# Selective scan: GpSimd makes the product of state and C row for five of sixteen states, with C rows loaded by DMA

## The chip, the cores and the metric

The kernel runs on the eight cores of one Trainium2 chip. Each core works alone on its own part of the output (one quarter of one of two batch elements), with no exchange between cores; the layers ahead of the last are computed by every core for its whole batch element. The metric is the device time of the slowest core in microseconds.

A core has five engines that the texts name: TensorE (PE; its weight loads stand apart as PEld), VectorE (DVE), ScalarE (ACT), GpSimd (POOL) and SyncE (SP, which here only issues DMAs and waits). They run side by side and wait for one another by semaphores.

## The reference, cut to what matters

The network has four layers. The change lies in layer 1, a Mamba layer: a selective scan over L = 4096 tokens with 256 inner channels and 16 states per channel.

```python
delta = softplus(einsum('blr,dr->bld', dt, dt_proj_w) + dt_proj_b)
A = -exp(A_log)
dA = exp(delta[..., None] * A)
dBu = delta[..., None] * B_ssm[:, :, None, :] * xc[..., None]
def step(h, inp):
    dA_t, dBu_t, C_t = inp
    h = dA_t * h + dBu_t
    y = einsum('bdn,bn->bd', h, C_t)          # sum over the 16 states
    return h, y
y = ys + xc * D
y = y * silu(z)
```

`B_ssm` and `C_ssm` are, for each token, one row of 16 numbers each, the same for all 256 channels. They come out of a projection of `xc` (8 + 16 + 16 rows).

## The kernel before, in words

`selective_scan` (L2309) handles the tokens in 8 chunks of 512 (`CPI`, `CH`). Channels lie on the 128 partitions, in two halves (`NHF`). Within a chunk it goes through the 16 states one after another; a global step g = 16 c + n stands for state n of chunk c. A step is this:

- ScalarE: `decays` (L2523), for each half, decay = exp(delta * a), 128x512, into a PSUM ring of three (`A_RING`), so that the decay of one half-step may start once the scan three half-steps back has ended. `keep` (L2530) copies the scan's last column into `state`.
- GpSimd: the drive (L2572), dx times the B row of state n, 128x1024 for both halves, into an SBUF ring of four (`U_RING`). The drive of step g waits until both scans of step g - 4 have ended. Once per chunk `times_x` (L2558) makes dx for the next chunk.
- VectorE: `scan` (L2619), once for each half, with the decay from PSUM and the drive from SBUF; `weigh` (L2625), the product of the state with the C row, 128x1024, with h from SBUF and the C row from PSUM, into the SBUF ring `hc` of three (`HC_RING`). The order by hand is: scan of half 0 of step g, weigh of step g - 1, scan of half 1 of step g.
- TensorE: `spread_c` (L2430), a matmul with a one-hot matrix that spreads the C row of a step over the 128 partitions into one PSUM bank (`C_RING` is 1), and then four matmul instructions with the identity (L2463), which add hc to `y_ps` over the 16 states. The C row of step g + 1 is asked for ahead of the sums of step g.

The B rows reach the partitions by another way. ScalarE copies the projection's rows to SBUF (`copy_rows`), SyncE stores the B rows in DRAM (`store`, L2364), and loads them four at a time with a zero stride over the partitions (`load`, L2370), 1024 KB each, into a ring of two (`B_RING`). A load waits until the drives of the group that it overwrites are done.

Between the steps the projections for the next two chunks are worked off. The table `AT` (L2241) gives each part a slot, and `in_gap` (L2346) issues it there on its engine: slot 2n lies after the scan of half 0 of step n, slot 2n + 1 after that of half 1. On VectorE these are `low_rows` (slot 6), `round_off` (L2599, slot 15), `log_error` (L2603, slot 16), `add_error` (L2608, slot 17), `make_delta` (L2613, slot 20), `make_x` (L2583, slot 24) and `make_gate` (slot 26). `finish` (L2632) closes the chunk before after step 1: two instructions that read `y_ps` and two (L2641) that multiply y by the gate. L2603, L2608, L2613, L2583 and L2641 have two SBUF tensors as inputs; L2599 has one SBUF tensor and two numbers.

Each stage of the network is a block of its own: all engines end one before the next begins, and SyncE clears the stage's semaphores.

Of the kernel before, what the change touches and what calls it, by code (L numbers as in the profile page):

```python
# [17 lines left out]
F32 = mybir.dt.float32  # L18
# [3 lines left out]
ALU = mybir.AluOpType  # L22
# [3 lines left out]
P = 128  # L26
# [5 lines left out]
CH = 512  # L32
# [11 lines left out]
DIN, NST, DTR, NCONV = 256, 16, 8, 4  # L44
# [2183 lines left out]
NHF = DIN // P  # L2228
# [5 lines left out]
A_RING, U_RING, H_RING, HC_RING, C_RING, B_RING, B_GROUP = 3, 4, 4, 3, 1, 2, 4  # L2234
X_RING = 3
KEEP_LAG = 2
TAIL_AT = (25, 26, 27)
TAKE_AT = 2

# [69 lines left out]
def selective_scan(nc, k, X, XN, w_conv, w_z, w_x, w_dt, w_out, cols, a, one, pick, dbl):  # L2309
# [3 lines left out]
    with ExitStack() as c_:  # L2313
# [5 lines left out]
        half_bias = m.sb("ss_half_bias", [P, NHF])  # L2319
        mag, em, ln1, err, relu = (m.sb(f"ss_{n}", [P, NHF, CH]) for n in ("mag", "em", "ln1", "err", "relu"))  # L2320
        b_row = m.sb("ss_b_row", [P, B_RING, B_GROUP, CH])
        rows_dram = nc.dram_tensor("ss_rows_dram", [2, NST, CH], F32)
        drive = m.sb("ss_drive", [P, U_RING, NHF, CH])
        h, hc = m.sb("ss_h", [P, H_RING, NHF, CH]), m.sb("ss_hc", [P, HC_RING, NHF, CH])
        state = m.sb("ss_state", [P, NST, NHF])
# [2 lines left out]
        xz_ps = dt_ps = work_ps  # L2328
        c_ps, y_ps = m.ps("ss_c_ps", [P, C_RING, CH]), m.ps("ss_y_ps", [P, NHF, CH])
        names = ("x_ready", "z_ready", "x_read", "z_read", "x_made", "z_made", "halved", "rows_ready", "rows_copied", "rows_low", "dt_ready", "mag_done", "em_done",  # L2330
                 "ln_done", "relued", "err_done", "delta_done", "dx_done", "rows_stored", "b_loaded0", "b_loaded1", "c_ready", "decayed", "driven",
                 "scanned", "kept", "weighed", "summed", "y_done", "gated", "out_ready", "added", "reset")
        S = {n: m.sem(f"ss_{n}") for n in names}
        b_loaded = (S["b_loaded0"], S["b_loaded1"])
        block = c_.enter_context(nc.Block())
        TAP = NCONV - 1

        def tokens(c, shift=0, size=CH):
            return ds(c * CH - shift, size)

        def need(eng, sem, count):

            if count > 0:
                eng.wait_ge(S[sem], count)
# [15 lines left out]
        @block.sync  # L2360
        def _(sp):
            groups = NST // B_GROUP

            def store(c):  # L2364

                sp.wait_ge(S["rows_copied"], 2 * c + 2)
                sp.dma_start(rows_dram.ap()[c % 2, :, :], rows[DTR:DTR + NST, :]).then_inc(S["rows_stored"], 16)
                sp.wait_ge(S["rows_stored"], 16 * (c + 1))

            def load(c, group):  # L2370

                need(sp, "driven", (c * groups + group - B_RING + 1) * B_GROUP)
                spread = bass.AP(tensor=rows_dram, offset=((c % 2) * NST + group * B_GROUP) * CH, ap=[[0, P], [1, B_GROUP * CH]])
                sp.dma_start(b_row[:, group % B_RING, :, :].rearrange("p n t -> p (n t)"), spread)\
                  .then_inc(b_loaded[group % B_RING], 16)

            store(0)
            for group in range(B_RING):
                load(0, group)
            for c in range(CPI):  # L2380
                for group in range(B_RING, groups):
                    load(c, group)
                if c + 1 < CPI:
                    store(c + 1)
                    for group in range(B_RING):
                        load(c + 1, group)
            for sem in b_loaded:
                sp.wait_ge(sem, 16 * CPI * groups // B_RING)

        @block.tensor  # L2390
        def _(pe):
            def project_x(n, tap):

                def step(c):
                    shift = TAP - tap
                    o = shift if c == 0 else 0
                    if n == 0 and tap == TAP:
                        need(pe, "relued", NHF * c)
                    mm = pe.matmul(xz_ps[:, n, o:CH], w_conv[:, tap, n * P:(n + 1) * P], XN[:, tokens(c, shift - o, CH - o)],
                                   start=(tap == TAP), stop=(tap == 0), skip_group_check=True)  # L2400
                    if tap == 0:
                        mm.then_inc(S["x_ready"], 1)
                return step

            def project_z(n):
                def step(c):
                    pe.wait_ge(S["x_read"], NHF * c + n + 1)
                    pe.matmul(xz_ps[:, n, :], w_z[:, n * P:(n + 1) * P], XN[:, tokens(c)], start=True, stop=True).then_inc(S["z_ready"], 1)
                return step

            def project_rows(c):

                pe.wait_ge(S["z_made"], c + 1)
                need(pe, "added", c - 2)
                pe.wait_ge(S["x_made"], c + 1)
                for n in range(NHF):
                    mm = pe.matmul(dt_ps[0:NROW, 0, :], w_x[:, n, :], xc[:, c % X_RING, n, :], start=(n == 0), stop=(n == NHF - 1))
                mm.then_inc(S["rows_ready"], 1)

            def project_dt(c):  # L2420
                pe.wait_ge(S["rows_copied"], 2 * c + 2)
                pe.wait_ge(S["rows_low"], c + 1)
                for n in (1, 0):
                    pe.matmul(dt_ps[:, n, :], w_dt[:, n * P:(n + 1) * P], rows[0:DTR, :], start=True, stop=True).then_inc(S["dt_ready"], 1)

            stage_a = [(AT["x"][n] + TAP - tap, project_x(n, tap)) for n in range(NHF) for tap in range(TAP, -1, -1)]
            stage_a += [(AT["z"][n], project_z(n)) for n in range(NHF)]
            stage_b = [(AT["rows"], project_rows), (AT["dt"], project_dt)]

            def spread_c(g):  # L2430

                need(pe, "weighed", g - C_RING + 1)
                pe.matmul(c_ps[:, g % C_RING, :], pick[:, g % NST, :], dbl[:, g // NST % 2, :], start=True, stop=True)\  # L2433
                    .then_inc(S["c_ready"], 1)

            def tail(c, part):

                if part == 0:
                    need(pe, "z_made", min(c + 4, CPI))
                    need(pe, "relued", NHF * min(c + 3, CPI))  # L2440
                    need(pe, "added", c)
                    pe.matmul(dt_ps[:, 0, :], k["ident"][:, :], X[:, tokens(c)], start=True, stop=False, skip_group_check=True)
                else:
                    if part == 1:
                        pe.wait_ge(S["gated"], NHF * (c + 1))
                    mm = pe.matmul(dt_ps[:, 0, :], w_out[:, part - 1, :], y[:, part - 1, :], start=False, stop=(part == NHF), skip_group_check=True)
                    if part == NHF:
                        mm.then_inc(S["out_ready"], 1)

            in_front(stage_a, stage_b)  # L2450
            for g in range(C_RING):
                spread_c(g)
            for c in range(CPI):
                for n in range(NST):
                    g = c * NST + n
                    if g + C_RING < CPI * NST:
                        spread_c(g + C_RING)

                    if n == 0:
                        need(pe, "y_done", NHF * c)  # L2460
                    pe.wait_ge(S["weighed"], g + 1)
                    for half in range(NHF):
                        mm = pe.matmul(y_ps[:, half, :], k["ident"][:, :], hc[:, g % HC_RING, half, :], start=(n == 0), stop=(n == NST - 1),  # L2463
                                       skip_group_check=True)
                    mm.then_inc(S["summed"], 1)
                    for slot in (2 * n, 2 * n + 1):
                        in_gap(stage_a, stage_b, c, slot)
                        if c and slot in TAIL_AT:
                            tail(c - 1, TAIL_AT.index(slot))
            for part in range(NHF + 1):  # L2470
                tail(CPI - 1, part)
# [85 lines left out]
        def _(pool):  # L2557
            def times_x(c):  # L2558
                pool.wait_ge(S["delta_done"], 2 * c + 2)
                pool.tensor_tensor(dx[:, c % 2, :, :], delta[:, c % 2, :, :], xc[:, c % X_RING, :, :], ALU.mult).then_inc(S["dx_done"], 1)  # L2560

            times_x(0)
            for g in range(CPI * NST):
                c, n = g // NST, g % NST
                if n == 0:
                    pool.wait_ge(S["dx_done"], c + 1)
# [10 lines left out]
        def _(dve):  # L2577
# [45 lines left out]
                                       state[:, g % NST, half:half + 1], ALU.mult, ALU.add).then_inc(S["scanned"], 1)  # L2623

            def weigh(g):  # L2625
                dve.wait_ge(S["scanned"], NHF * (g + 1))
                dve.wait_ge(S["c_ready"], g + 1)
                need(dve, "summed", g - HC_RING + 1)
                row = c_ps[:, g % C_RING, :].unsqueeze(1).to_broadcast([P, NHF, CH])
                dve.tensor_tensor(hc[:, g % HC_RING, :, :], h[:, g % H_RING, :, :], row, ALU.mult).then_inc(S["weighed"], 1)  # L2630

            def finish(c):  # L2632
# [13 lines left out]
            for c in range(CPI):  # L2646
                for n in range(NST):
                    g = c * NST + n
                    dve.wait_ge(S["driven"], g + 1)

                    need(dve, "weighed", g - H_RING + 1)
                    need(dve, "kept", g - H_RING + 1)
                    scan(g, 0)
                    in_gap(stage_a, stage_b, c, 2 * n)
# [95 lines left out]
```

## Time and profile before

| | us |
|---|---|
| median of 3 runs | 2869.76 (2860.58 to 2981.41) |
| profiled execution | 2850.93 |
| its span on the slowest core (core 3) | 2849.3 |
| spans of the eight cores | 2818.0 to 2849.3 |
| VectorE busy, whole span | 2086.0 (73%) |
| TensorE busy, whole span | 2438.4 (86%) |
| GpSimd busy, whole span | 885.8 (31%) |
| first and last start of a scan (L2622) | 482.9 and 1030.1 |
| one product of VectorE with the C row (L2630), mean | 1.197, 128 of them |
| one drive on GpSimd (L2572), mean | 2.428, 128 of them |

The shares of the whole span average over six different stages. The change touches one of them alone, from about 482 to 1037 us of the span, so its busy times and waits are read from that stretch. Rows of the order of time give the start of an instruction in us from the start of the span, its length, and in brackets how long its engine was idle before it and what ended that.

### The profile page before, as it was taken

Reading aid. Unit: us, or ns where it says so; the run is one execution under the profiler, and the core shown is the slowest. Engines: PE = TensorE matmul, PEld = TensorE weight load, DVE = VectorE, ACT = ScalarE, POOL = GpSimd, SP = SyncE. Lnnn points to the kernel's source line nnn. Section 1 sums busy time; section 2 is a strip of 40 time slices with the busy share of each in tenths; the row PEclk is TensorE's granted clock in tenths of the full one; section 3 lists DMA queues with packets and bytes.
Section 4 is the critical chain, followed back from the end, with each engine's and each line's share of the span. In section 5 each row is a group of like instructions: output and inputs, shape, how many; then the busy total and the mean of one; then the engine's idle time right before and its main releaser. Section 6 shows DMA issues by size and latency. Waiting matters only on the chain. (4 is left out here: it accounts for less than half of the span.)

```text
span 2849.3 us, 39024 instructions; the slowest of 8 cores (2818.0 to 2849.3 us)
## 1 busy us (share of the span) xinstructions
PE 2438.4 (86%) x13313; PEld 1296.7 (46%) x13313; DVE 2086.0 (73%) x3734; ACT 1469.2 (52%) x2611; POOL 885.8 (31%) x707
## 2 busy tenths in 40 slices
PE   5989956777777778999978789999999999977798
PEld 3767722233233236677746433333333333323565
DVE  6767765999999976666556567878888887646443
ACT  4867734455554443344530224556666667634564
POOL 3133223565565642455654420000000000012442
PEclk9999977999998898999989857999999999988899
DMA  3000001111111100000000250001001000024552
GB/s 105 2 2 2 2 24 45 60 60 60 60 60 60 75 1 0 1 1 1 1 9 1 38 140 27 16 6 42 16 5 47 12 5 5 22 71 152 172 154 62
DMA packets 55576, 115.41 MB, mean 41 GB/s; under 512 B 10364, under 2 KB 38372, under 8 KB 49700
## 3 DMA queue, kind: packets, MB, share of 16 engines
q1 hardware_dynamic: 54660, 102.24, 12.0%
q0 software_dynamic: 720, 10.68, 1.0%
q8 instruction: 108, 1.77, 0.3%
q14 instruction: 88, 0.72, 0.1%
HBM read 86.49 MB, written 23.00 MB: 38 GB/s over the span
## 5 line engine op out<-in xcount | busy, mean ns | idle before, releaser
L829 DVE TENSOR_REDUCE l3s_part_max<-l3s_max_ps 128x1 f32<-128x512 f32 (+3 forms) x1152 | 674.1, 639 | 197.8 <-PE l3s_max_ps L723 132.0
L813 ACT ACTIVATE l3s_weights<-l3s_exp_ps 128x1024 f32<-128x1024 f32 (+1 forms) x576 | 517.9, 952 | 384.6 <-PE l3s_exp_ps L695 237.9
L2572 POOL TENSOR_TENSOR ss_drive<-ss_dx,ss_b_row 128x1024 f32<-128x1024 f32 x128 | 310.6, 2428 | 211.2 <-DVE ss_h L2622 211.0
L2527 ACT ACTIVATE ss_decay<-ss_delta,mb_a 128x512 f32<-128x512 f32 x256 | 176.9, 692 | 272.9 <-DVE ss_h L2622 272.9
L2622 DVE TENSOR_TENSOR_SCAN ss_h<-ss_decay,ss_state,ss_drive 128x512 f32<-128x512 f32 x256 | 315.3, 1265 | 0.0
L746 PE MATMUL l3s_out_ps<-l3s_weights,l_v_all 128*32 128x512 f32 (+3 forms) x2304 | 307.7, 597 | 0.0
L2463 PE MATMUL ss_y_ps<-ss_hc,ident 128*128 128x512 f32 x512 | 275.9, 666 | 14.0 <-DVE ss_y L2637 13.9
L601 POOL TENSOR_TENSOR l_part<-l_q,l_k 128x512 f32<-128x512 f32 x8 | 10.2, 1270 | 848.4 <-DMA l_k<-l_ctx 848.4
L723 PE MATMUL l3s_max_ps<-l_k,l_q 48*128 48x512 f32 (+3 forms) x576 | 202.8, 513 | 43.0 <-DMA l_k<-l_part 22.2
L1063 POOL TENSOR_TENSOR l2s_low<-l2s_full,l2s_high 128x512 fp32r<-128x512 f32 (+2 forms) x144 | 171.9, 1196 | 185.1 <-ACT l2s_high L1036 168.6
L723 PE MATMUL l3s_max_ps<-l_part 48*128 48x512 f32 (+3 forms) x576 | 182.9, 462 | 16.3 <-DVE l3s_part_max L829 11.2
L723 PEld LDWEIGHTS l3s_max_ps<-l_k,l_q 48*128 48x128 f32 x576 | 89.7, 206 | 209.6 <-DVE l3s_part_max L829 161.9
L1035 ACT ACTIVATE l2s_full<-l2s_exp_ps 128x512 f32<-128x512 f32 (+2 forms) x144 | 81.1, 563 | 194.9 <-PE l2s_exp_ps L982 144.0
L2433 PE MATMUL ss_c_ps<-mb_dbl,mb_pick 104*128 104x512 f32 x128 | 72.0, 562 | 124.0 <-DVE ss_hc L2630 123.8
L2128 ACT ACTIVATE na_prob<-na_neg,na_low 128x330 f32<-128x330 f32 x256 | 143.7, 563 | 62.8 <-DVE na_low L2184 62.8
L1085 DVE TENSOR_REDUCE l2s_part_max<-l2s_max_ps 128x1 f32<-128x512 f32 (+2 forms) x144 | 92.0, 645 | 101.9 <-PE l2s_max_ps L955 90.4
L2184 DVE CUSTOM_DVE_ANT_0 na_neg<-na_s_ps,na_table 128x330 f32<-128x330 f32 x256 | 113.1, 499 | 67.9 <-PE na_s_ps L2056 67.7
L723 PEld LDWEIGHTS l3s_max_ps<-l_part 48*128 48x128 f32 x576 | 78.5, 185 | 182.1 <-DVE l3s_part_max L829 157.2
L1866 DVE TENSOR_TENSOR lf_w_low<-lf_w_ps,lf_w_high 128x512 bf16<-128x512 f32 x128 | 86.5, 690 | 99.4 <-ACT lf_w_high L1854 99.3
L2630 DVE TENSOR_TENSOR ss_hc<-ss_h,ss_c_ps 128x1024 f32<-128x1024 f32 x128 | 153.2, 1197 | 1.4 <-issue 1.1
L2463 PEld LDWEIGHTS ss_y_ps<-ss_hc,ident 128*128 128x128 f32 x512 | 105.5, 208 | 97.7 <-issue 73.9
L1783 PE MATMUL lf_w_ps<-lf_toep,lf_u 128*128 128x512 f32 x384 | 131.8, 459 | 16.3 <-DMA lf_u<-stu_u_freq 12.0
(381 smaller groups left out, 4726.2 us busy)
## 6 DMA issues: line engine op xcount, KB each, us to landing
ss_b_row<-ss_rows_dram SPq DMA_DIRECT2D x32, 1024.0 KB, 5.5
stu_toep_raw<-stu_spectra SPq DMA_DIRECT2D x128, 136.0 KB, 3.2
l_qk<-l_part POOLq DMA_DIRECT2D x4, 2048.0 KB, 15.3
stu_u_freq<-ot_u_hat SPq DMA_DIRECT2D x32, 256.0 KB, 4.0
lf_u<-stu_u_freq SPq DMA_DIRECT2D x32, 256.0 KB, 3.1
l_ctx<-l3s_out SPq DMA_DIRECT2D x128, 34.0 KB
l_part<-l_qk SPq DMA_DIRECT2D x32, 128.0 KB
na_raw<-L_raw SPq DMA_DIRECT2D x2, 1232.0 KB
```

The source lines that it names most:

```text
L723: mm = pe.matmul(max_ps[:, g % M_RING, 0:width], q[p % 2][r:r + QROWS, (SB * s + t) * P:(SB * s + t + 1) * P], kk[p % 2][u][r:r + QROWS, c ...
L746: mm = pe.matmul(out_ps[r:r + 32, q0:CH], v_all[:, at:at + 32], weights[:, e % PW_RING, u, q0:CH], start=(j < 2), stop=(j >= SB * s + SB - ...
L813: act.activation(weights[:, e % PW_RING, :, q0:CH], exp_ps[:, e % E_RING, :, q0:CH], ACT.Exp, scale=scale)\
L829: dve.tensor_reduce(part_max[:, u, t, ck:ck + 1], max_ps[:, g % M_RING, 0:width], AX, ALU.max).then_inc(reduced, 1)
L1063: pool.tensor_tensor(low[:, g % L2_W, q0:CH], full[:, g % L2_W, q0:CH], high[:, g % L2_W, q0:CH].bitcast(F32), ALU.subtract).then_inc(low_ ...
L1783: mm = pe.matmul(w_ps[:, g % W_BANKS, :], u[:, un, f, par, :], toep[tn][:, s % T_RING, :, late:late + OWN_R * NK], start=(un + tn == 0), s ...
L2128: act.activation(prob[:, g % PROB_RING, :], neg[:, h, :], ACT.Exp, scale=-1.0, bias=low[:, h:h + 1], accum_out=total[:, t % RING, h:h + 1] ...
L2463: mm = pe.matmul(y_ps[:, half, :], k["ident"][:, :], hc[:, g % HC_RING, half, :], start=(n == 0), stop=(n == NST - 1), skip_group_check=True)
L2527: act.activation(decay[:, s % A_RING, :], delta[:, g // NST % 2, half, :], ACT.Exp, scale=a[:, half, g % NST:g % NST + 1])\
L2572: pool.tensor_tensor(drive[:, g % U_RING, :, :], dx[:, c % 2, :, :], row, ALU.mult).then_inc(S["driven"], 1)
L2622: dve.tensor_tensor_scan(h[:, g % H_RING, half, :], decay[:, s % A_RING, :], drive[:, g % U_RING, half, :], state[:, g % NST, half:half + ...
L2630: dve.tensor_tensor(hc[:, g % HC_RING, :, :], h[:, g % H_RING, :, :], row, ALU.mult).then_inc(S["weighed"], 1)
```

## The change

For the states 2, 5, 8, 11 and 14 of each chunk (`BY_POOL`) the product of h and the C row is made by GpSimd and not by VectorE; the other eleven stay. VectorE still reads its C rows from PSUM; GpSimd's come from DRAM: the store now holds the C rows too (32 rows of 2 KB, not 16), and SyncE loads each of the five rows, spread over the partitions (256 KB), into an SBUF ring of two. On TensorE `spread_c` is left out for the five states. On GpSimd the product of step g - 4 stands in the queue just ahead of the drive of step g. Waits for a product ask for the engine that makes it.

```diff
+BY_POOL = (2, 5, 8, 11, 14)
+CROW_RING = 2
...
+        c_row = m.sb("ss_c_row", [P, CROW_RING, CH])
+        rows_dram = nc.dram_tensor("ss_rows_dram", [2, 2 * NST, CH], F32)
...
+        def pool_before(g):
+            return g // NST * len(BY_POOL) + sum(n < g % NST for n in BY_POOL)
+        def dve_before(g):
+            return g - pool_before(g)
+        def wait_weighed(eng, g):
+            if g >= 0:
+                if g % NST in BY_POOL:
+                    eng.wait_ge(S["pool_weighed"], pool_before(g + 1))
+                else:
+                    eng.wait_ge(S["weighed"], dve_before(g + 1))
...
# SyncE
-                sp.dma_start(rows_dram.ap()[c % 2, :, :], rows[DTR:DTR + NST, :]).then_inc(S["rows_stored"], 16)
+                sp.dma_start(rows_dram.ap()[c % 2, :, :], rows[DTR:DTR + 2 * NST, :]).then_inc(S["rows_stored"], 16)
...
+            def load_c(i):
+                c, n = i // len(BY_POOL), BY_POOL[i % len(BY_POOL)]
+                need(sp, "pool_weighed", i - CROW_RING + 1)
+                spread = bass.AP(tensor=rows_dram, offset=((c % 2) * 2 * NST + NST + n) * CH, ap=[[0, P], [1, CH]])
+                sp.dma_start(c_row[:, i % CROW_RING, :], spread).then_inc(c_loaded[i % CROW_RING], 16)
+            def load_c_before(g):
+                for i in range(CPI * len(BY_POOL)):
+                    c, n = i // len(BY_POOL), BY_POOL[i % len(BY_POOL)]
+                    if g - B_GROUP <= c * NST + n < g:
+                        load_c(i)
             store(0)
             for group in range(B_RING):
                 load(0, group)
+            load_c_before(B_GROUP)
             for c in range(CPI):
                 for group in range(B_RING, groups):
                     load(c, group)
+                    load_c_before(c * NST + group * B_GROUP)
                 if c + 1 < CPI:
                     store(c + 1)
+                load_c_before((c + 1) * NST)
+                if c + 1 < CPI:
                     for group in range(B_RING):
                         load(c + 1, group)
+                        if group == 0:
+                            load_c_before((c + 1) * NST + B_GROUP)
...
# TensorE
             def spread_c(g):
-                need(pe, "weighed", g - C_RING + 1)
+                need(pe, "weighed", dve_before(g))
...
-                    if g + C_RING < CPI * NST:
-                        spread_c(g + C_RING)
+                    if g + 1 < CPI * NST and (g + 1) % NST not in BY_POOL:
+                        spread_c(g + 1)
...
-                    pe.wait_ge(S["weighed"], g + 1)
+                    wait_weighed(pe, g)
...
# GpSimd
+            def weigh(g):
+                i = pool_before(g)
+                pool.wait_ge(S["scanned"], NHF * (g + 1))
+                pool.wait_ge(c_loaded[i % CROW_RING], 16 * (i // CROW_RING + 1))
+                need(pool, "summed", g - HC_RING + 1)
+                row = c_row[:, i % CROW_RING, :].unsqueeze(1).to_broadcast([P, NHF, CH])
+                pool.tensor_tensor(hc[:, g % HC_RING, :, :], h[:, g % H_RING, :, :], row, ALU.mult).then_inc(S["pool_weighed"], 1)
             times_x(0)
-            for g in range(CPI * NST):
+            for g in range(CPI * NST + U_RING):
+                if g >= U_RING and (g - U_RING) % NST in BY_POOL:
+                    weigh(g - U_RING)
+                if g >= CPI * NST:
+                    continue
...
# VectorE
             def weigh(g):
+                if g % NST in BY_POOL:
+                    return
                 dve.wait_ge(S["scanned"], NHF * (g + 1))
-                dve.wait_ge(S["c_ready"], g + 1)
+                dve.wait_ge(S["c_ready"], dve_before(g + 1))
...
-                    need(dve, "weighed", g - H_RING + 1)
+                    wait_weighed(dve, g - H_RING)
```

## Rows read from the trace of the kernel before

**Rows 1.** Busy time by stretch: stretch, its us, engine busy (x instructions), PEclk, DMA, GB/s.

```profile
482.00:1031.00 549.00, 412.82 (x850) 161.59 (x851) 540.97 (x459) 267.68 (x493) 326.80 (x133) 0.91 0.16 58
```

**Rows 2.** One line's instructions, seven lines of VectorE: min/median/max ns, first and last start.

```profile
L2622 DVE TENSOR_TENSOR_SCAN ss_h<-ss_decay,ss_state,ss_drive x256: 1249/1269/1278, 482.9 to 1030.1; 128x512 f32<-128x512 f32 x128
...
L2630 DVE TENSOR_TENSOR ss_hc<-ss_h,ss_c_ps x128: 1185/1193/1222, 486.4 to 1031.4; 128x1024 f32<-128x1024 f32 x128
...
L2603 DVE TENSOR_TENSOR ss_err<-ss_em,ss_err x8: 1227/2182/2186, 469.8 to 939.8; 128x1024 f32<-128x1024 f32 x8
...
L2608 DVE TENSOR_TENSOR ss_relu<-ss_relu,ss_err x8: 1190/1194/1226, 471.1 to 944.2; 128x1024 f32<-128x1024 f32 x8
...
L2613 DVE TENSOR_TENSOR ss_delta<-ss_relu,ss_ln x8: 1225/2418/2423, 472.4 to 950.0; 128x1024 f32<-128x1024 f32 x8
...
L2583 DVE SCALAR_TENSOR_TENSOR ss_xc<-ss_tanh_x,ss_half_x x8: 1225/2420/3033, 455.2 to 887.5; 128x1024 f32<-128x1024 f32 x8
...
L2641 DVE SCALAR_TENSOR_TENSOR ss_y<-ss_y,ss_gate x16: 677/682/1762, 558.5 to 1036.7; 128x512 f32<-128x512 f32 x16
```

**Rows 3.** Waits, 482 to 1031 (VectorE), 470 to 1045 (SyncE): us in total, times, longest.

```profile
DVE mb_dbl L2593 <- ACT ss_rows L2501: 6.1, 7, 2.0
...
SPq L2374 <- POOL ss_drive L2572: 417.6, 23, 21.2
```

**Rows 4.** Groups on GpSimd, 470 to 1045: busy us, mean ns | idle before, releaser.

```profile
L2572 POOL TENSOR_TENSOR ss_drive<-ss_dx,ss_b_row 128x1024 f32<-128x1024 f32 x128 | 310.6, 2428 | 211.2 <-DVE ss_h L2622 211.0
L2560 POOL TENSOR_TENSOR ss_dx<-ss_delta,ss_xc 128x1024 f32<-128x1024 f32 x8 | 24.8, 3094 | 34.9 <-DVE ss_delta L2613 34.9
```

**Rows 5.** Groups of ScalarE and TensorE in that stage, same columns.

```profile
L2527 ACT ACTIVATE ss_decay<-ss_delta,mb_a 128x512 f32<-128x512 f32 x256 | 176.9, 692 | 272.9 <-DVE ss_h L2622 272.9
...
L2433 PE MATMUL ss_c_ps<-mb_dbl,mb_pick 104*128 104x512 f32 x128 | 72.0, 562 | 124.0 <-DVE ss_hc L2630 123.8
```

**Rows 6.** Order of time on VectorE, two chunk ends and parts of a chunk.

```profile
698.88 1.38 DVE L2637 SCALAR_TENSOR_TENSOR ss_y<-ss_xc,mb_cols,ss_y_ps 128x512 f32<-128x512 f32 x2
...
724.77 0.67 DVE L2599 TENSOR_SCALAR ss_err<-ss_em 128x1024 f32<-128x1024 f32 x1
...
730.97 1.19 DVE L2608 TENSOR_TENSOR ss_relu<-ss_relu,ss_err 128x1024 f32<-128x1024 f32 x1
...
734.39 2.45 DVE L2622 TENSOR_TENSOR_SCAN ss_h<-ss_decay,ss_state,ss_drive 128x512 f32<-128x512 f32 x2
736.76 2.42 DVE L2613 TENSOR_TENSOR ss_delta<-ss_relu,ss_ln 128x1024 f32<-128x1024 f32 x1
...
740.23 2.45 DVE L2622 TENSOR_TENSOR_SCAN ss_h<-ss_decay,ss_state,ss_drive 128x512 f32<-128x512 f32 x2
742.60 1.19 DVE L2630 TENSOR_TENSOR ss_hc<-ss_h,ss_c_ps 128x1024 f32<-128x1024 f32 x1
743.71 2.45 DVE L2622 TENSOR_TENSOR_SCAN ss_h<-ss_decay,ss_state,ss_drive 128x512 f32<-128x512 f32 x2
...
769.49 1.38 DVE L2637 SCALAR_TENSOR_TENSOR ss_y<-ss_xc,mb_cols,ss_y_ps 128x512 f32<-128x512 f32 x2
```

**Rows 7.** Order of time on GpSimd in the same chunk.

```profile
731.19 3.19 POOL L2572 TENSOR_TENSOR ss_drive<-ss_dx,ss_b_row 128x1024 f32<-128x1024 f32 x1 [3.55 <-DVE ss_h L2622]
735.75 2.35 POOL L2572 TENSOR_TENSOR ss_drive<-ss_dx,ss_b_row 128x1024 f32<-128x1024 f32 x1 [1.36 <-DVE ss_h L2622]
...
745.07 2.35 POOL L2572 TENSOR_TENSOR ss_drive<-ss_dx,ss_b_row 128x1024 f32<-128x1024 f32 x1 [1.12 <-DVE ss_h L2622]
747.38 3.34 POOL L2560 TENSOR_TENSOR ss_dx<-ss_delta,ss_xc 128x1024 f32<-128x1024 f32 x1
```

**Rows 8.** DMA issues, 470 to 1045: KB each, median us to landing.

```profile
ss_b_row<-ss_rows_dram SPq DMA_DIRECT2D x30, 1024.0 KB, 5.3
ss_rows_dram<-ss_rows SPq DMA_DIRECT2D x7, 32.0 KB, 5.4
```

More of the change, by code:

```diff
@@ L2321, in selective_scan @@
         b_row = m.sb("ss_b_row", [P, B_RING, B_GROUP, CH])
-        rows_dram = nc.dram_tensor("ss_rows_dram", [2, NST, CH], F32)
+        c_row = m.sb("ss_c_row", [P, CROW_RING, CH])
+        rows_dram = nc.dram_tensor("ss_rows_dram", [2, 2 * NST, CH], F32)
         drive = m.sb("ss_drive", [P, U_RING, NHF, CH])
@@ L2330, in selective_scan @@
         names = ("x_ready", "z_ready", "x_read", "z_read", "x_made", "z_made", "halved", "rows_ready", "rows_copied", "rows_low", "dt_ready", "mag_done", "em_done",
-                 "ln_done", "relued", "err_done", "delta_done", "dx_done", "rows_stored", "b_loaded0", "b_loaded1", "c_ready", "decayed", "driven",
-                 "scanned", "kept", "weighed", "summed", "y_done", "gated", "out_ready", "added", "reset")
+                 "ln_done", "relued", "err_done", "delta_done", "dx_done", "rows_stored", "b_loaded0", "b_loaded1", "c_loaded0", "c_loaded1", "c_ready", "decayed", "driven",
+                 "scanned", "kept", "weighed", "pool_weighed", "summed", "y_done", "gated", "out_ready", "added", "reset")
         S = {n: m.sem(f"ss_{n}") for n in names}
         b_loaded = (S["b_loaded0"], S["b_loaded1"])
+        c_loaded = (S["c_loaded0"], S["c_loaded1"])
         block = c_.enter_context(nc.Block())
         TAP = NCONV - 1
+        def pool_before(g):
[8 more added lines that the diff above has]
+                    eng.wait_ge(S["weighed"], dve_before(g + 1))
         def tokens(c, shift=0, size=CH):
@@ L2372, in load @@
                 need(sp, "driven", (c * groups + group - B_RING + 1) * B_GROUP)
-                spread = bass.AP(tensor=rows_dram, offset=((c % 2) * NST + group * B_GROUP) * CH, ap=[[0, P], [1, B_GROUP * CH]])
+                spread = bass.AP(tensor=rows_dram, offset=((c % 2) * 2 * NST + group * B_GROUP) * CH, ap=[[0, P], [1, B_GROUP * CH]])
                 sp.dma_start(b_row[:, group % B_RING, :, :].rearrange("p n t -> p (n t)"), spread)\
                   .then_inc(b_loaded[group % B_RING], 16)
+            def load_c(i):
[8 more added lines that the diff above has]
+                        load_c(i)
             store(0)
@@ L2382, in _ @@
                     load(c, group)
+                    load_c_before(c * NST + group * B_GROUP)
                 if c + 1 < CPI:
                     store(c + 1)
+                load_c_before((c + 1) * NST)
+                if c + 1 < CPI:
                     for group in range(B_RING):
                         load(c + 1, group)
+                        if group == 0:
+                            load_c_before((c + 1) * NST + B_GROUP)
             for sem in b_loaded:
                 sp.wait_ge(sem, 16 * CPI * groups // B_RING)
+            for n, sem in enumerate(c_loaded):
+                sp.wait_ge(sem, 16 * ((CPI * len(BY_POOL) + CROW_RING - 1 - n) // CROW_RING))
         @block.tensor
@@ L2430, in spread_c @@
             def spread_c(g):
-                need(pe, "weighed", g - C_RING + 1)
-                pe.matmul(c_ps[:, g % C_RING, :], pick[:, g % NST, :], dbl[:, g // NST % 2, :], start=True, stop=True)\
+                need(pe, "weighed", dve_before(g))
+                pe.matmul(c_ps[:, 0, :], pick[:, g % NST, :], dbl[:, g // NST % 2, :], start=True, stop=True)\
                     .then_inc(S["c_ready"], 1)
@@ L2450, in _ @@
             in_front(stage_a, stage_b)
-            for g in range(C_RING):
-                spread_c(g)
+            spread_c(0)
             for c in range(CPI):
@@ L2625, in weigh @@
             def weigh(g):
+                if g % NST in BY_POOL:
+                    return
                 dve.wait_ge(S["scanned"], NHF * (g + 1))
-                dve.wait_ge(S["c_ready"], g + 1)
+                dve.wait_ge(S["c_ready"], dve_before(g + 1))
                 need(dve, "summed", g - HC_RING + 1)
-                row = c_ps[:, g % C_RING, :].unsqueeze(1).to_broadcast([P, NHF, CH])
+                row = c_ps[:, 0, :].unsqueeze(1).to_broadcast([P, NHF, CH])
                 dve.tensor_tensor(hc[:, g % HC_RING, :, :], h[:, g % H_RING, :, :], row, ALU.mult).then_inc(S["weighed"], 1)
```

## The prediction

> **What bounds the kernel now.** I read the busy time by stretch first. In the scan's stage [rows 1] VectorE is busy 540.97 of 549.00 us, GpSimd 326.80, ScalarE 267.68; TensorE's 412.82 counts pipelined matmuls and shows no queue by itself. So VectorE sets the length. Its instructions [rows 2] are 256 scans (median 1269 ns) and 128 products with the C row (1193 ns); the others belong to the chunk's projections. The waits [rows 3] say the same from the other side: in these 549 us VectorE waits 6.1 us for the copied rows (seven times) and for nothing else worth counting, while GpSimd sits idle 211.2 us before its products [rows 4] and ScalarE 272.9 us before its decays [rows 5], both until a scan ends. Last I read one stretch in order of time [rows 6]: from scan pair to scan pair is 743.71 - 740.23 = 3.48 us, and from the start of the product to the next scan 743.71 - 742.60 = **1.11 us**. This pitch, not the 1.19 us of duration (neighbours overlap by 0.08), is what a product costs on the path. A whole chunk lasts 769.49 - 698.88 = 70.61 us there.
>
> **The change, part by part.** *Removed from VectorE:* 5 products in each of 8 chunks, 40 x 1.11 = **44.4 us**, all on the path.
>
> *Added on GpSimd:* 40 products of the same form as the drive's (a 128x1024 tile by a row that is spread over both halves). The drive's mean is 2428 ns [rows 4]; in line behind one another two instructions start 747.38 - 745.07 = 2.31 us apart [rows 7]. I take 2.31 us: 40 x 2.31 = 92 us, beside VectorE's work. The cover is GpSimd's idle time. Per chunk it then runs 16 drives, 5 products and one dx: 22 x 2.31 = 50.8 us, and a chunk of VectorE will last about 66 us (below), so 15 us are left. The cover is thin in places: over three steps with one moved product, GpSimd needs 4 x 2.31 = 9.24 us and VectorE 2 x 3.48 + 2.37 = 9.33. It keeps up, with its queue full. A drive may come late by this: it is released when the scan four steps back ends and is needed three steps later, some 9.3 us; with a product ahead of it and one instruction of backlog it takes 3 x 2.31 = 6.9 us. Cost 0. If the backlog were two instructions more, VectorE would wait for it.
>
> *The port that both engines read through.* VectorE's instructions with two SBUF tensors have two lengths in rows 2: 1227 or 2182 ns (L2603), 1225 or 2418 (L2613), 1225 or 2420 (L2583), 682 or 1762 (L2641, one of each pair). L2613 begins at 736.76 [rows 6], one microsecond into a drive (735.75, 2.35 long [rows 7]), and ends a normal length after that drive does. In turn the drive at 731.19 takes 3.19 us because L2608 (730.97) was first. One instruction at a time has the way. Scans and products, whose other input is in PSUM, keep within 1278 and 1222 ns whatever GpSimd does. Today these waits are 0.96 + 1.19 + 1.20 + 1.08 = 4.4 us per chunk. I laid out a chunk after the change: t = 0 where its first scan begins, 1.19 per scan, 1.11 per product that stays, the projections' instructions at their lengths in rows 2, and a wait for the GpSimd instruction under way put in each time. The scans of steps 0 to 15 then end at 3.5, 7.0, 14.0, 17.6, 21.1, 24.6, 27.0, 30.5, 37.9, 41.4, 47.0, 50.5, 55.2, 59.8, 63.3 and 65.7 us; after the end of step n GpSimd runs the product of n, if it is one of the five, and the drive of n + 4. The moved product of step 5 starts at 24.6 and the drive behind it at 26.9; the next drive, released at 27.0, runs from 29.2 to 31.55. L2599 (round-off), which today slips in just ahead of GpSimd at 724.77 and takes 0.67, comes at 30.5 and waits **1.05 us**. L2603 then waits 1.12, L2613 1.05, L2583 1.12, L2641 1.0, as today; L2608 comes when GpSimd has just run dry, and waits 0, as today. So 5.3 us instead of 4.4 per chunk. Bounds: 0 (all find the way free: 4.4 us per chunk gained) and a full 2.31 us for each of the seven (rival 1). I take the layout's value, near to what rows 2 show: in the 7 chunks with projections about 7 x 1.0 = **7 us** lost.
>
> The Trainium skill ("SBUF — State Buffer", Who interferes with whom) has a rule on this: a VectorE instruction with two SBUF inputs contends with a GpSimd instruction that reads SBUF, and whichever starts first holds the shared pair for its whole length. By it every microsecond added on GpSimd is one in which VectorE may be shut out, which speaks against the change; the sum would be that of rival 1 if each met a fresh instruction. The trace agrees on the lock (2.42 us for L2613 in rows 6).
>
> *TensorE:* 40 C row matmuls fall away (562 ns mean [rows 5]), hidden, worth 0. The sums of a moved state wait for GpSimd: 2.4 us after its scans end without backlog, where VectorE's own product ends 1.19 + 1.11 = 2.3 us after; with backlog 4.6. Behind that wait in TensorE's queue stand the projections and the C row two steps on. Today its idle time before a C row is 124.0 us until a product frees the bank [rows 5]. A late row would cost VectorE 0 to 2 us each; I take 0, since at steps 2 and 11 no conv taps follow, and at 5 and 8 VectorE has projection work before it needs that row.
>
> *ScalarE:* with a product gone VectorE runs four scans in a row. A decay takes 692 ns [rows 5] and is released three scans ahead, so 2.4 us with two scans between; the steps of the projections lie in between. Bounds 0 and 1.1 us a place (the saved time itself); I take 0.
>
> *SyncE and DMA:* 40 loads of 256 KB and a store of 64 instead of 32 KB stand in SyncE's queue. Today it waits 417.6 us for drives [rows 3], and a 1024 KB load lands in 5.3 us [rows 8]; DMA is 0.16 busy. New is that the load for step 14 waits for GpSimd's product of step 8 (41.3 in the layout), and behind it stands the next chunk's first B load, which could go at drive 11 (34.4). It lands by about 48, and its drive starts at 58.6. Cost 0; the cover is 10 us. The doubled store: 0 (the 32 KB one lands in 5.4 us), seven times at most one more microsecond, off the path.
>
> Three semaphores more to clear: under 0.3 us.
>
> *Sum:* 44.4 - 7 = 37 us less. The chunk: 70.6 - 5.5 + 1 = 66 us. The profiled execution took 2850.93 us (span 2849.3), so 2814 by its own time. It lies 19 us under the median of the runs shown (2869.76); the two runs that agree with it are 2860.58 and 2869.76, and the mean of these three is 2860. I put the forecast there: 2860 - 37 = **2823 us**, 1.3% less.
>
> **Rivals.** *1. The port (slower).* Place: the seven two-input or wide VectorE instructions of each chunk (L2599, L2603, L2608, L2613, L2583, two L2641). Price: a full GpSimd instruction each, 7 x 2.31 = 16.2 us instead of 4.4, so 7 x 11.8 = 83 us, less 44 = +39: **2899 us**. It decides from a mean wait of (4.4 + 5.5) / 7 = 1.4 us each, and is slower beyond it. For it: GpSimd's queue will be full in most steps. Against: the waits shown end within 1.2 us, because GpSimd's instruction starts at a scan's end and VectorE comes one scan (1.19) later. Half of it, some 42 us, would eat the gain: 2858.
>
> *2. GpSimd on the path.* If each moved product stood on the path, 40 x 2.31 - 44.4 = +48: **2908 us**. For it: 2.35 us for such a product [rows 7] against 1.19. Against: 15 us of slack per chunk; it would take (66 - 6.4) / 22 = 2.7 us per instruction, with 6.4 us for VectorE's turns at the port, and only instructions held up by VectorE show more in rows 7. The Trainium skill ("GPSIMD Engine Reference", Engine selection) advises VectorE for elementwise work, GpSimd being about twice as slow with two inputs; the trace agrees (2.35 / 1.19 = 1.97), and by that rule alone the result would be this rival's.
>
> *3. A new wait takes the place of the product* (late C row, late decay): up to 1.11 us at each of the 40 places, so nothing is gained: **2860 us**. Against: the idle times of rows 4 and 5.
>
> *4. More than the sum:* lock waits of today vanish as phases shift, 7 x 4.4 = 31 us more: 2860 - 44 - 31 = **2785 us**.
>
> **How the numbers follow.** Forecast 0.69 (gain 25 to 48), rival 1 in full 0.06 and half 0.10, rival 2 0.02, rival 3 0.08, rival 4 0.05. 2% is 57 us, about what a measurement of this kernel can tell from no change, and the largest product gain is 44. Faster by over 2%: rival 4 and 0.03 of the forecast by scatter of 10 us (as between the runs shown), 0.08; slower by over 2%: both slow rivals at their worst, 0.04; within: 0.88. Range: down to 2860 - 48 less 10 of scatter, 2802; up to the cases without gain, 2864. Outside lie rival 1 in full, rivals 2 and 4 and some scatter.
>
> **What would show it.** In the changed profile: VectorE's product 88 times at 1.19 us; GpSimd's at 2.3 to 2.5 us, 40 times; a chunk of about 66 us; L2599's counterpart stretched from 0.67 to about 1.7 us; no VectorE wait on a drive, a C row or a decay above a few us. I am wrong if two-input instructions stretch to over 3 us, if VectorE's waits for GpSimd appear, or if GpSimd's product takes over 2.7 us.

## The result and the profile after

The changed kernel takes 2819.84 us (median of four runs, 2803.44 to 2829.38), the kernel before 2865.69 in the same comparison; the ratio is 0.9855 with an interval of 0.9814 to 0.9895, some 41 us less. In some executions the cores of one die ran at a lower clock and took some per cent longer; the ratios leave these out, the medians don't. A second comparison, with more rounds, gave 0.9891 (0.9855 to 0.9926), some 31 us less. The forecast was 2823 us and 37 us less. The change's own stage gained **28 us**, not 37: one wait that the prediction named and priced at zero came true.

The stage first. One line's instructions, the scan on VectorE: min/median/max in ns, first and last start.

```profile
L2674 DVE TENSOR_TENSOR_SCAN ss_h<-ss_decay,ss_state,ss_drive x256: 1247/1259/1284, 486.3 to 1005.7; 128x512 f32<-128x512 f32 x128
```

From first to last scan these are 519.4 us, against 1030.1 - 482.9 = 547.2 before [rows 2]. Before, every core has 547; after, they lie between 515.9 and 519.5, mean 518.4. This length differs by at most 4 us from core to core, in most kernels by less than 1, while the part behind the last scan, which the change does not touch, takes 1801 us in the profiled execution before and 1812 and 1797 in two of the changed kernel (means over the cores). So the stage is what the experiments are read by.

Busy time in that stretch (columns as in rows 1):

```profile
486.30:1005.70 519.40, 403.59 (x806) 158.54 (x807) 501.65 (x419) 265.98 (x492) 423.15 (x173) 0.89 0.24 82
```

VectorE still has the most work, but it is now 18 us short of full, where it lacked 8 in rows 1; GpSimd went from 60% to 81%. The groups on VectorE in the stretch (busy us, mean ns of one | idle before, releaser):

```profile
L2684 DVE TENSOR_TENSOR ss_hc<-ss_h,ss_c_ps 128x1024 f32<-128x1024 f32 x87 | 104.2, 1198 | 9.1 <-issue 8.7 <-DVE ss_h L2674 0.4
L2695 DVE SCALAR_TENSOR_TENSOR ss_y<-ss_y,ss_gate 128x512 f32<-128x512 f32 x14 | 17.1, 1258 | 0.0
L2655 DVE TENSOR_TENSOR ss_err<-ss_em,ss_err 128x1024 f32<-128x1024 f32 x7 | 15.2, 2170 | 0.0
L2665 DVE TENSOR_TENSOR ss_delta<-ss_relu,ss_ln 128x1024 f32<-128x1024 f32 x7 | 15.0, 2144 | 0.0
L2635 DVE SCALAR_TENSOR_TENSOR ss_xc<-ss_tanh_x,ss_half_x 128x1024 f32<-128x1024 f32 x6 | 14.5, 2418 | 0.0
L2651 DVE TENSOR_SCALAR ss_err<-ss_em 128x1024 f32<-128x1024 f32 x7 | 13.2, 1884 | 0.0
...
L2645 DVE TENSOR_TENSOR mb_dbl<-ss_work_ps,mb_dbl 40x512 fp32r<-40x512 f32 x7 | 4.8, 684 | 7.8 <-ACT ss_rows L2541 7.8
```

and on GpSimd:

```profile
L2624 POOL TENSOR_TENSOR ss_drive<-ss_dx,ss_b_row 128x1024 f32<-128x1024 f32 x126 | 311.7, 2492 | 15.9 <-DVE ss_h L2674 15.3
L2608 POOL TENSOR_TENSOR ss_hc<-ss_h,ss_c_row 128x1024 f32<-128x1024 f32 x40 | 100.3, 2508 | 80.4 <-DVE ss_h L2674 80.3
```

The two-input instructions kept about their lengths of before [rows 2], L2665 alone being 0.27 us shorter, but round-off (L2651, L2599 before) went from 0.67 to 1.88 us: that is the lock that the layout had put there. New is the first line's idle time. Under "issue" the profile finds no releaser; rows in order of time show whose it is. VectorE at a chunk's end and through the next chunk:

```profile
678.10 4.80 DVE L2674 TENSOR_TENSOR_SCAN ss_h<-ss_decay,ss_state,ss_drive 128x512 f32<-128x512 f32 x4
684.63 1.22 DVE L2684 TENSOR_TENSOR ss_hc<-ss_h,ss_c_ps 128x1024 f32<-128x1024 f32 x1 [1.73 <-issue]
...
690.44 1.38 DVE L2691 SCALAR_TENSOR_TENSOR ss_y<-ss_xc,mb_cols,ss_y_ps 128x512 f32<-128x512 f32 x2
...
714.53 1.88 DVE L2651 TENSOR_SCALAR ss_err<-ss_em 128x1024 f32<-128x1024 f32 x1
...
721.95 1.19 DVE L2660 TENSOR_TENSOR ss_relu<-ss_relu,ss_err 128x1024 f32<-128x1024 f32 x1
...
758.67 1.38 DVE L2691 SCALAR_TENSOR_TENSOR ss_y<-ss_xc,mb_cols,ss_y_ps 128x512 f32<-128x512 f32 x2
```

GpSimd beside it:

```profile
708.86 2.36 POOL L2608 TENSOR_TENSOR ss_hc<-ss_h,ss_c_row 128x1024 f32<-128x1024 f32 x1 [1.06 <-DVE ss_h L2674]
711.18 7.44 POOL L2624 TENSOR_TENSOR ss_drive<-ss_dx,ss_b_row 128x1024 f32<-128x1024 f32 x3
722.10 3.24 POOL L2608 TENSOR_TENSOR ss_hc<-ss_h,ss_c_row 128x1024 f32<-128x1024 f32 x1 [3.49 <-DVE ss_h L2674]
```

and TensorE at the chunk's end:

```profile
674.76 0.80 PE L2474 MATMUL ss_c_ps<-mb_dbl,mb_pick 104*128 104x512 f32 x1 [3.92 <-DVE ss_hc L2684]
675.35 3.62 PE L2503 MATMUL ss_y_ps<-ss_hc,ident 128*128 128x512 f32 x4
678.76 1.91 PE L2483 MATMUL ss_work_ps<-X,ident 128*128 128x512 f32 x2
680.47 2.12 PE L2503 MATMUL ss_y_ps<-ss_hc,ident 128*128 128x512 f32 x4
682.42 1.88 PE L2487 MATMUL ss_work_ps<-ss_y,mb_w_out 128*128 128x512 f32 x4
683.74 0.80 PE L2474 MATMUL ss_c_ps<-mb_dbl,mb_pick 104*128 104x512 f32 x1
```

The chunk lasts 758.67 - 690.44 = 68.2 us, not 66. Four scans stand in one line now (4.80 us), as foreseen, and ScalarE's decays come in time. Behind them, the product of step 15 waits 1.73 us, and it starts at 684.63 when the C row matmul begun at 683.74 is done. That row stood behind the sums of step 12, the output projection's first part, the sums of step 13 and the projection's rest. All of that started late, since TensorE had idled 3.92 us, and ran slowly. Granted clock over these stretches (columns as in rows 1):

```profile
674.70:678.70 4.00, 3.94 (x5) 1.84 (x6) 4.00 (x5) 1.51 (x3) 4.00 (x2) 0.50 0.27 109
678.70:682.40 3.70, 3.70 (x7) 1.58 (x6) 3.70 (x4) 2.15 (x4) 3.40 (x3) 0.70 0.00 0
682.40:684.60 2.20, 2.20 (x7) 1.14 (x6) 0.50 (x1) 0.32 (x2) 2.20 (x2) 1.00 0.00 0
```

At 0.50, that is 1.2 GHz, four sums take 3.62 us; at full clock (2.4 GHz) 1.88.

### The profile page after: what moved, and what is told of

It reads as the page before. It is cut to its first block and busy times, and to the rows that moved or that the text cites. A ratio compares the mean times of both kernels' runs of the same rounds, so it can differ in the third digit from the quotient of the medians.

```text
span 2827.6 us, 38988 instructions; the slowest of 8 cores (2790.4 to 2827.6 us)
## 1 busy us (share of the span) xinstructions
PE 2435.0 (86%) x13273; PEld 1304.0 (46%) x13273; DVE 2048.8 (72%) x3694; ACT 1467.6 (52%) x2611; POOL 983.7 (35%) x747
## 3 DMA queue, kind: packets, MB, share of 16 engines
q8 instruction: 108, 1.77, 0.3%
## 5 line engine op out<-in xcount | busy, mean ns | idle before, releaser
L2624 POOL TENSOR_TENSOR ss_drive<-ss_dx,ss_b_row 128x1024 f32<-128x1024 f32 x128 | 316.4, 2490 | 15.9 <-DVE ss_h L2674 15.3
L1783 PE MATMUL lf_w_ps<-lf_toep,lf_u 128*128 128x512 f32 x384 | 142.6, 491 | 14.7 <-DMA lf_u<-stu_u_freq 12.1
L1768 POOL TENSOR_TENSOR lf_toep<-stu_toep_raw,lf_toep 128x544 fp32r<-128x544 f32 x64 | 86.3, 1349 | 150.9 <-ACT lf_toep L1839 150.9
L955 PE MATMUL l2s_max_ps<-l_k,l_q 128*128 128x512 f32 (+3 forms) x432 | 130.0, 424 | 7.0 <-DVE l2s_part_max L1085 4.2
```

What stands on the lines that cost most here:

```text
L955: mm = pe.matmul(out, left[i][:, rows], right[j][:, cols], start=(n == 0), stop=(n == 2), skip_group_check=True)
L1783: mm = pe.matmul(w_ps[:, g % W_BANKS, :], u[:, un, f, par, :], toep[tn][:, s % T_RING, :, late:late + OWN_R * NK], start=(un + tn == 0), s ...
L2624: pool.tensor_tensor(drive[:, g % U_RING, :, :], dx[:, c % 2, :, :], row, ALU.mult).then_inc(S["driven"], 1)
```

## The experiments

**The C row asked for early.** When the next step's product is GpSimd's, TensorE can spread the row of the step after it at once: VectorE's last product has already freed the bank.

```diff
-                    if g + 1 < CPI * NST and (g + 1) % NST not in BY_POOL:
-                        spread_c(g + 1)
+                    nxt = g + 1 if (g + 1) % NST not in BY_POOL else g + 2
+                    if nxt < CPI * NST and g % NST not in BY_POOL:
+                        spread_c(nxt)
```

Expected:

> TensorE asks for the C row of the step after a moved one as soon as VectorE's last product has freed the bank, ahead of the sums and projections in between; nothing else differs from the changed kernel. Theory A (the product of step 15 waits because its C row stands in TensorE's queue behind the sums of step 13 and the output projection): that wait of 1.1 to 1.8 us at the chunk ends, 8 to 10 us in all, is gone, a middle chunk lasts about 66.5 instead of 68.2 us, and the stage from the first to the last scan takes about 509 instead of 516 to 519 us. Theory B (it waits for a free hc buffer, that is for the sums of step 12): the wait stays and the stage is as long as before this edit, since the C row in front delays the sums. Theory C (it waits for nothing but a fixed cost after four scans in a row): the wait stays.

Measured: ratio 0.9818 (0.9782 to 0.9853), the stage 509.1 to 509.7 us on all cores. VectorE's waits there:

```profile
DVE mb_dbl L2646 <- ACT ss_rows L2542: 5.5, 7, 2.0
DVE ss_y L2692 <- PE ss_y_ps L2504: 2.7, 1, 2.7
DVE ss_hc L2685 <- issue: 1.8, 1, 1.8
```

Of 9.1 us of waits before a product 1.8 are left (one wait), and the stage is 9 us shorter than the mean of the changed kernel's cores. Theory A holds, at its number.

**Four hc buffers**, the rival's own test: `HC_RING` 3 becomes 4.

> The changed kernel with four hc buffers in place of three. Theory A (the product of step 15 waits for its C row): the waits of 1.1 to 1.8 us at the chunk ends stay and the stage takes 516 to 519 us. Theory B (it waits for a free hc buffer): they go, and the stage takes about 509 us.

Measured: 2804.81 us in one run, the stage 519.2 to 519.4 us, and the wait untouched:

```profile
DVE ss_hc L2684 <- issue: 8.7, 5, 1.8
```

Theory B falls: no buffer was missing.

**State 4 in place of 5.**

```diff
-BY_POOL = (2, 5, 8, 11, 14)
+BY_POOL = (2, 4, 8, 11, 14)
```

> States 2, 4, 8, 11, 14 on GpSimd in place of 2, 5, 8, 11, 14. Theory A (round-off L2651 is stretched from 0.67 to 1.7 us because GpSimd is in the middle of a drive, and shuts it out): with the product one step earlier GpSimd has run dry when round-off comes, so it takes 0.67 us again, and a middle chunk is 1.0 to 1.2 us shorter, the stage 7 to 8 us. Theory B (round-off is stretched by something else, say more traffic by DMA): it keeps 1.7 us and the stage its length.

Measured: ratio 0.9786 (0.9752 to 0.9821), the stage 504.9 to 505.1 us. Two groups on VectorE, the products and round-off:

```profile
L2684 DVE TENSOR_TENSOR ss_hc<-ss_h,ss_c_ps 128x1024 f32<-128x1024 f32 x88 | 105.3, 1197 | 4.4 <-DVE ss_h L2674 2.5 <-issue 1.8
...
L2651 DVE TENSOR_SCALAR ss_err<-ss_em 128x1024 f32<-128x1024 f32 x8 | 5.7, 717 | 6.2 <-ACT ss_em L2553 6.2
```

Round-off is back at 0.72 us, so theory A holds for it: (1884 - 717) x 7 = 8.2 us. But the stage gained 13 to 14 us, not 7 to 8. The rest is the C row, whose waits between the first and the last scan shrank from 9.1 to 3.8 us (the 4.4 above count the last product too) though nothing there was edited. The order of time on TensorE at a chunk's end shows why:

```profile
668.03 0.80 PE L2474 MATMUL ss_c_ps<-mb_dbl,mb_pick 104*128 104x512 f32 x1 [3.92 <-DVE ss_hc L2684]
668.62 3.18 PE L2503 MATMUL ss_y_ps<-ss_hc,ident 128*128 128x512 f32 x4
671.64 1.02 PE L2483 MATMUL ss_work_ps<-X,ident 128*128 128x512 f32 x2
```

The idle time is the same 3.92 us, but the two projection matmuls behind the sums already run at full clock (1.02 us, 1.91 with the change), and the sums take 3.18 and not 3.62; the granted clock is 0.60 over 668.0 to 672.0 us. How long TensorE stays at the lower level after the same pause differs from one kernel to the other, and from one chunk end to the next: with state 4 one of them, at 808 us, still has a wait of 1.77 us. Why, the runs don't settle; keeping TensorE busy through the pause was not tried.

**Both edits.**

> C row asked for early and states 2, 4, 8, 11, 14 on GpSimd. Theory A (round-off's lock is a cost of its own, 7 x 1.05 us, and the remaining short waits of 2.5 us for the C row go with the early C row): stage 501 to 503 us, against 509 with the early row alone and 505 with the other state alone. Theory B (the other state shortened the stage only because the C row came in time): stage 505 to 509 us.

Measured: ratio 0.9810 (0.9753 to 0.9866), the stage 501.0 to 501.4 us: theory A.

```profile
L2685 DVE TENSOR_TENSOR ss_hc<-ss_h,ss_c_ps 128x1024 f32<-128x1024 f32 x87 | 104.0, 1195 | 0.2 <-DVE ss_h L2675 0.2
L2696 DVE SCALAR_TENSOR_TENSOR ss_y<-ss_y,ss_gate 128x512 f32<-128x512 f32 x14 | 18.4, 1354 | 0.0
```

No product waits any more. With both edits 547.2 - 501.2 = 46 us are gained, where 40 products at 1.11 us are 44.4: the prediction's first term, free of what the change had charged, and the 1.4 us that products waited in the kernel before.

**The loads alone.** The kernel before, with the larger store and the 40 loads into a tile that nobody reads; each load waits until the load before it into the same buffer has landed.

```diff
+            def load_c(i):
+                c, n = i // len(BY_POOL), BY_POOL[i % len(BY_POOL)]
+                if i >= 2:
+                    sp.wait_ge(c_loaded[i % 2], 16 * (i // 2))
+                ...
+                sp.dma_start(c_row[:, i % 2, :], spread).then_inc(c_loaded[i % 2], 16)
```

> The kernel before, with the C rows stored and the five rows of each chunk loaded as in the change, into a tile that nobody reads; all products stay on VectorE. Theory A (stores and loads lie beside the work): the stage is 547 us as in the kernel before, within 2, and the ratio 1.00. Theory B (they hold up SyncE's queue and so the drives, or the SBUF): VectorE waits for drives, and the stage is 5 us or more longer.

Measured: ratio 1.0002 (0.9980 to 1.0025), the stage 547.0 to 547.3 us. The traffic costs nothing by itself. This run lacks the loads' wait for GpSimd's products; in the changed kernel VectorE never waits for a drive either.

**Each moved product twice.**

```diff
+                pool.tensor_tensor(spare[:, 0, :, :], h[:, g % H_RING, :, :], row, ALU.mult).then_inc(S["spared"], 1)
                 pool.tensor_tensor(hc[:, g % HC_RING, :, :], h[:, g % H_RING, :, :], row, ALU.mult).then_inc(S["pool_weighed"], 1)
```

> GpSimd makes each of the five products of a chunk twice, the first time into a spare tile that nobody reads. Theory A (GpSimd has some 10 us of slack per chunk and no more): 5 x 2.31 = 11.6 us more per chunk use it up; VectorE begins to wait for drives and for the summed products, the stage is 5 to 30 us longer than with the change, and GpSimd is idle under 5% of it. Theory B (GpSimd stays hidden): the stage stays at 516 to 519 us. Theory C (GpSimd is already on the path with each product): the stage is 40 x 2.31 = 92 us longer.

Measured: 2847.89 us in the profiled execution and 2860.42 in another, against 2849.34 before; the stage 561.8 to 565.9 us, some 44 longer than with the change. That lies between theories A and C, and A's channel was wrong too: VectorE waits for no drive. Busy time and waits on core 0 (stage 562 us):

```profile
484.50:1046.50 562.00, 410.35 (x809) 166.92 (x809) 504.85 (x416) 263.99 (x493) 518.12 (x212) 0.88 0.26 75
```

```profile
PE ss_y_ps L2504 <- POOL ss_hc L2610: 120.3, 39, 5.7
DVE ss_hc L2686 <- issue: 43.1, 16, 4.1
```

GpSimd is busy 92% of the stretch, not over 95, and the extra 92 us come back as 43.1 us of waits before VectorE's products (47.7 with the smaller ones): TensorE waits 120.3 us for late moved products, and the C rows stand behind that wait. In order of time, eleven of the twelve waits of 2 us and more follow a C row that ran right behind sums which had waited for GpSimd. Again a C row is late in TensorE's queue, at five times the cost.

**Six and seven states**, with the early C row: states 2, 4, 8, 10, 12, 14, and then 6 as well.

> C row early, six states on GpSimd: 2, 4, 8, 10, 12, 14. Theory A (a moved product is worth 1.11 us as long as GpSimd has slack): 8.9 us less than with five, stage 493 to 495 us. Theory B (GpSimd's queue is full, the sixth product goes back into longer waits at the port and for C rows): stage 500 us or more.

> C row early, seven states on GpSimd: 2, 4, 6, 8, 10, 12, 14, every second step of the middle of the chunk. Per chunk GpSimd then runs 24 x 2.31 = 55.4 us and gives way to VectorE for some 6 us, VectorE's chunk would be 62 to 64 us. Theory A (slack still left): 9 us less than with six, less the 7 us of the round-off, which meets a product of step 6 again: stage 491 to 494 us. Theory B (GpSimd sets the pace): stage longer than with six, VectorE waiting for drives.

Measured with six: ratio 0.9824 (0.9767 to 0.9882), the stage 504.3 to 504.7 us, longer than with five.

```profile
L2685 DVE TENSOR_TENSOR ss_hc<-ss_h,ss_c_ps 128x1024 f32<-128x1024 f32 x79 | 94.7, 1198 | 7.2 <-issue 3.6 <-DVE ss_h L2675 1.9 <-PE ss_c_ps L2474 1.7
L2696 DVE SCALAR_TENSOR_TENSOR ss_y<-ss_y,ss_gate 128x512 f32<-128x512 f32 x14 | 23.6, 1721 | 0.0
```

Against both edits with five: 8 x 1.11 = 8.9 us less for the products, 7.0 more before them, 23.6 - 18.4 = 5.2 more in the gate's two-input instructions (L2696), together 3.3 more; measured 3.3. Theory B, with both of its places. Seven states: 0.9835 (0.9785 to 0.9885), 504.1 to 504.9 us, neither theory's number: no better than six, and waits for drives only begin (1.6 us). Round-off, behind a product of step 6 again, takes 1.83 us (0.71 with six), as that expectation said. Six and seven states were tried in one placing each, and six also moves 11 to 10 and 12.

**The change and the better version, timed again side by side.**

> The changed kernel as it is, timed in five rounds on the same chip as the next run. Its profile showed 28 us less in the scan's stage and the timed runs some 41 us (30 to 53) in all. Theory A (the stage is all that the change touches, the rest is scatter of the other stages): the ratio comes out near 1 - 28/2850 = 0.990, between 0.986 and 0.993. Theory B (something outside the stage gains as well): 0.9855 or less again, and the part after the last scan is shorter than in the kernel before by 10 us or more.

> C row early, states 2, 4, 8, 11, 14, timed in five rounds beside the changed kernel. The stages differ by 518.4 - 501.2 = 17 us, so if the rest is scatter, the ratio should be 0.006 below that of the changed kernel, at 0.983 to 0.985 by theory A.

Measured: 0.9891 (0.9855 to 0.9926) for the change, theory A; its stage is 519.5 us, and the part behind it 1797 us, 4 less than before. The version with both edits: 2787.94 us, 0.9782 (0.9756 to 0.9808). That is 0.005 below what theory A gave: its profile has 46 us less in the stage and 10 us less behind it (1791.5 against 1801.3, mean over the cores), in the attention layers, at a clock of 0.944 against 0.932 over the whole span. Whether the shorter stage brings that clock or it is scatter stays open; the other kernels' profiles lie between 1791 and 1812. This version's stage is the shortest of the study; by total time state 4 alone (0.9786) is as fast.

## Why the prediction was right, and where not

*What bounds the kernel:* right. VectorE sets the stage's length before and after, and a product taken from it is worth its pitch of 1.11 us when nothing takes its place: with both edits 46 us for 40 products.

*GpSimd's price and slack:* right. Its product takes 2354 ns in the median, and VectorE waits for no drive. The thin cover showed where it was expected, in a full queue: the third drive behind the product of step 5.

*The port:* right in place and size. In the layout the finish of the chunk before begins 6.98 us after the first scan; counted back from there (690.44 - 6.98 = 683.46), the product of step 5 starts at 25.4 us, 24.6 in the layout; round-off comes at 31.1 (30.5) and takes 1.17 us more than when it is free (1.05). Over seven chunks it takes 13.2 us, 8.5 more than in the kernel before; L2665 takes 1.9 less, the gate's instructions (L2695) 0.6 more and L2655 0.1 less, so the port costs 7.1 us in all, forecast 7. Add-error (L2660, 1.19 us) still slips ahead. The Trainium skill ("Perfetto Trace Analysis", Optimizing Scalar/DVE Operations) warns that offloading between VectorE and GpSimd might not help because of that port. The trace agrees on the port, 7.1 us here; it was a sixth of the 44.4 us taken from VectorE, so the offload paid all the same.

*TensorE:* **here the step failed.** "A late row would cost VectorE 0 to 2 us each; I take 0, since at steps 2 and 11 no conv taps follow, and at 5 and 8 VectorE has projection work before it needs that row." The list leaves out the fifth moved state, 14. Ahead of the row of step 15 stands the output projection of the chunk before, and VectorE has nothing to do there but scans. On the profile's core the wait is 1.7 to 1.8 us at five chunk ends and 0.4 at one, 9.1 us in all. In the kernel before, products waited 1.4 us, 1.1 of it once, in mid-chunk. So 7.7 us stand where the sum had 0. The row also came late because TensorE was at 1.2 GHz after 3.92 us of idle time; the prediction's layout had VectorE and GpSimd in it and not TensorE. It is rival 3 at one place of five: the size was inside the bounds of 0 to 2 us, the place was missed.

*ScalarE, SyncE and DMA:* right at 0, but for the copied rows, for which VectorE waits 7.8 us, not 6.1. With three semaphores more, the gap between this stage's last instruction and the next stage's first went from 2.39 to 2.56 us, inside the 0.3 us allowed.

*The sum*, for the core of the profile, against these groups of VectorE in the kernel before (482.9 to 1030.1 us):

```profile
L2630 DVE TENSOR_TENSOR ss_hc<-ss_h,ss_c_ps 128x1024 f32<-128x1024 f32 x127 | 151.9, 1196 | 1.4 <-issue 1.1
L2613 DVE TENSOR_TENSOR ss_delta<-ss_relu,ss_ln 128x1024 f32<-128x1024 f32 x7 | 16.9, 2417 | 0.0
L2641 DVE SCALAR_TENSOR_TENSOR ss_y<-ss_y,ss_gate 128x512 f32<-128x512 f32 x14 | 16.5, 1218 | 0.0
...
L2599 DVE TENSOR_SCALAR ss_err<-ss_em 128x1024 f32<-128x1024 f32 x7 | 4.7, 666 | 0.0
```

-44.4 (products) + 7.1 (port) + 7.7 (C rows) + 1.7 (copied rows) = -27.9; measured -(547.2 - 519.4) = -27.8. The forecast was -37. That the total of 2823 us came out closer (2819.84) is luck in part: the two comparisons put the whole at -41 and -31, around -37, with a scatter of the other stages as large as the miss.

*The rivals:* 1 didn't happen with five products; with six the gate's instructions show its beginning. 2 didn't happen. 4 neither: the old lock waits stayed.

## What to carry to other kernels

An engine with idle time takes work at the price of what it then delays. Here, of 44 us taken from VectorE, the port took back 7 and a row that stood behind other work in a third engine's queue 8. So list, for every moved piece, what stands behind its new wait in each queue, piece by piece, and ask for a result as soon as its buffer is free, not where its turn was before. Which of several equal pieces is moved can matter as much as how many: one state's place was worth 8 us, a sixth product, in the one placing tried, less than nothing.

## What the runs showed of the hardware that was not expected

With each product made twice, round-off took 6.90 to 6.92 us four times: twice on the profile's core (core 2), once each on cores 1 and 6. VectorE and GpSimd at one of these:

```profile
730.92 6.90 DVE L2653 TENSOR_SCALAR ss_err<-ss_em 128x1024 f32<-128x1024 f32 x1
```

```profile
730.30 6.97 POOL L2626 TENSOR_TENSOR ss_drive<-ss_dx,ss_b_row 128x1024 f32<-128x1024 f32 x3
```

Three drives ran without a gap, and it had to wait for all three (free, it takes 0.7 us). In the same place with the change it got its turn between two drives, and GpSimd's three took 7.44 us. The Trainium skill ("SBUF — State Buffer", Who interferes with whom) tells of a wait for the instruction that holds the port; these rows show a wait for three, which the prediction's "the GpSimd instruction under way" did not allow for. On core 5 of the same run, in the same chunk, it came 0.61 us into the first of three drives, as here (0.62), and took 2.29 us. What decides between one and three, these runs don't tell.

The other surprise is the clock's: after the same idle time of 3.92 us, four sums took 3.62 us in one kernel and 3.18 in another, with the granted clock at 0.50 over 674.7 to 678.7 us in the first and at 0.60 over 668.0 to 672.0 in the second. A C row was late in the one and hardly in the other.
